# Sharing the sorted blocks of a tile-routed layer between both batches, and a last attention step without a running state

### What is the reference?

```python
q, k, v = [gelu(xn @ W1 + b1) @ W2 + b2 for q, k, v]      # xn = layernorm(x)
out = einsum(einsum(q, k) / scale * tril, v)
x = x + layernorm(out) * ln_w + ln_b
idx = argmax(einsum(pe, sign(tile_sigs)))                 # one of 8 tiles per position, the same in both batches
x = x + (einsum(layernorm(x), W) + b)[idx]                # only the chosen tile's product is kept
```

### What was edited?

- The sorted buffer has 39 blocks for both batches (46 before). Blocks are ordered by when they fill, so 17 need only the rows of the first six steps, 21 only those of the first seven, and the rest need all rows. A row of the buffer has 260 values (259 before).
- The tile numbers are read into TensorE registers in the fronts of steps 4 to 7, two ahead of each hidden product, and not ahead of each slot's product.
- The bias no longer has a matmul of its own: the last input column of each tile's weights is subtracted from the others and replaced by the bias, and the last value of each normalized row is a constant 1 (a normalized row sums to zero, so its last value is minus the sum of the others). GpSimd does this to each tile.
- The last step computes its scores between all chunks directly, and its four outputs need the state of the step before alone; it does no state update and no transposes of k.
- The routing has more, and larger, VectorE instructions, spread over steps 0 to 2; the step buffer xres has three copies; the rows of step 0 are scattered in iteration 2, with those of step 1.

```diff
-NSLOT = NJ + NT - 1
-SLOTS = NB * NSLOT
+ROW = C + 4
+SLOTS = NB * NJ + NT - 1
+FIRST = (STEPS - 2) * CH - NT + 1
+EARLY = (STEPS - 1) * CH - NT + 1
+CLASSES = PER
...
-        wf = sb("wf", [P, NT, 2, KC * C], F32R)
+        wf = sb("wf", [P, 2, KC, NT * C], F32R)
...
-            return [ring[2], w_ps][n % 2] if n < NSLOT else [o_ps[0], ring[2], o_ps[1], w_ps][n % 4]
-        def y_before(n):
+            return w_ps if n < 2 else [ring[2], w_ps][n % 2] if n < 8 else [ring[2], w_ps, o_ps[1], s_ps][n % 4]
...
+            for n in range(H_ROWS, SLOTS):
+                if n == FIRST:
+                    rows_there(LAST)
+                if n == EARLY:
+                    rows_there(STEPS)
                 if n == ALL_ROWS:
                     sp.wait_ge(sent[0], 16 * REUSED)
                 load_slot(n)
...
+            tiles = []
+            def tile_number():
+                n = len(tiles)
+                if n < SLOTS:
+                    if n == 0:
+                        te.wait_ge(rv, ROUTED)
+                    tiles.append(te.value_load(tile_i[0:1, n:n + 1], min_val=0, max_val=(NT - 1) * C))
             def front_h(s, ms, first):
                 for m in ms:
+                    if 4 <= s < 8:
+                        tile_number()
+                        tile_number()
...
-                front_ktok(s + 1)
-                if s + 1 == LAST:
-                    tile_weights(NT - 1)
-                front_scores(s + 1)
+                if s + 1 < LAST:
+                    front_ktok(s + 1)
+                    front_scores(s + 1)
+            def last_scores(j):
+                if j == 0:
+                    te.wait_ge(q_lo, 2 * STEPS)
+                    te.wait_ge(k_lo, 2 * STEPS)
+                    te.wait_ge(sc_mask, LAST)
+                elif j == 2:
+                    te.wait_ge(v_sum, 2 * STEPS - 1)
+                last = mm3(sc_bank[j], [[kT[:, a, k, cols(j)] for a in range(2)] for k in range(KC)],
+                           [[qT[:, a, k, j * P:GT] for a in range(2)] for k in range(KC)])
+                if j != 2:
+                    last.then_inc(scores, 1)
+            def last_state(c):
+                if c == 0:
+                    te.wait_ge(s_lo, splits_before(LAST, 0))
+                i = CH * LAST + c
+                if c != 2:
+                    te.wait_ge(o_cen, i - 1 if c < 2 else i - 2)
+                mm3(last_o[c][:, 0:C], [[qT[:, a, k, cols(c)] for a in range(2)] for k in range(KC)],
+                    [[state[:, a, k * C:k * C + C] for a in range(2)] for k in range(KC)], stop=False)
+            def last_out(c):
+                if c == 0:
+                    te.wait_ge(v_lo, 2 * STEPS)
+                    te.wait_ge(off_lo, 3)
+                    te.wait_ge(sc_lo, STEPS)
+                pairs = []
+                for j in range(c):
+                    at = off_at[j] + (c - j - 1) * P
+                    pairs.append([sc_off[:, a, at:at + P] for a in range(2)])
+                pairs.append([scT[:, a, cols(c)] for a in range(2)])
+                mm3(last_o[c][:, 0:C], pairs, [[vtok[:, a, j, :] for a in range(2)] for j in range(c + 1)], start=False
+                    ).then_inc(o_ready, 1)
             def slot_transposes(n):
                 te.wait_ge(xnb_done, n + 1)
-                if n >= 3:
-                    te.wait_ge(xb_lo, n - 2)
+                if n == 0:
+                    te.wait_ge(ones_set, 1)
+                if before(t_bank, n) is not None:
+                    te.wait_ge(xb_lo, before(t_bank, n) + 1)
                 elif n == 0:
-                    te.wait_ge(ktok_lo, 2 * STEPS)
-                elif n == 1:
                     te.wait_ge(v_sum, 2 * STEPS)
                 else:
-                    te.wait_ge(sc_mask, STEPS)
+                    te.wait_ge(off_lo, 3)
+                    te.wait_ge(diagonal, CH - 1)
                 for k in range(KC):
                     last = te.transpose(t_bank(n)[:, cols(k)], xn[:, n % CH, cols(k)], ident[:, :])
                 last.then_inc(xb_t, 1)
             def slot_products(n):
-                t = te.value_load(tile_i[0:1, n % NSLOT:n % NSLOT + 1], min_val=0, max_val=NT - 1)
+                t = tiles[n]
                 y = y_bank(n)[:, 0:C]
                 te.wait_ge(xb_lo, n + 1)
-                if y_before(n) is not None:
-                    te.wait_ge(y_done, y_before(n) + 1)
-                te.matmul(y, ones_r[:, :], bias_hl[:, bass.ds(t * C, C)], start=True, stop=False)
+                if before(y_bank, n) is not None:
+                    te.wait_ge(y_done, before(y_bank, n) + 1)
+                elif n == 0:
+                    te.wait_ge(wf_lo, NT)
+                elif n < 8:
+                    te.wait_ge(off_lo, 3)
+                    te.wait_ge(diagonal, CH - 1)
+                else:
+                    te.wait_ge(o_cen, CH * STEPS)
                 mm3(y, [[xb_all[:, n % XB, a, cols(k)] for a in range(2)] for k in range(KC)],
-                    [[wf[:, bass.ds(t, 1), a, k * C:k * C + C].rearrange("p t c -> p (t c)") for a in range(2)]
-                     for k in range(KC)], start=False).then_inc(y_ps, 1)
-            def slots(ns):
-                for n in ns:
-                    if n + 2 < SLOTS:
-                        slot_transposes(n + 2)
-                    slot_products(n)
+                    [[wf[:, a, k, bass.ds(t, C)] for a in range(2)] for k in range(KC)]).then_inc(y_ps, 1)
...
+            last_scores(0)
+            last_scores(1)
             slot_transposes(0)
+            last_scores(2)
+            last_scores(3)
+            last_state(0)
+            last_state(1)
+            last_state(2)
             slot_transposes(1)
-            back_chunk(LAST, 0)
-            te.wait_ge(rv, ROUTED)
-            te.wait_ge(wf_lo, NT)
-            te.wait_ge(bias_lo, NT)
-            for c in range(1, CH):
-                slots((2 * c - 2, 2 * c - 1))
-                back_chunk(LAST, c)
-            slots(range(2 * CH - 2, NSLOT))
-            te.wait_ge(o_cen, CH * STEPS)
-            slots(range(NSLOT, SLOTS))
+            slot_products(0)
+            last_out(0)
+            last_out(1)
+            last_out(2)
+            last_state(3)
+            slot_transposes(2)
+            last_out(3)
+            slot_transposes(3)
+            for n in range(1, SLOTS):
+                if n + 3 < SLOTS:
+                    slot_transposes(n + 3)
+                slot_products(n)
...
-                nc.scalar.activation(xn[:, n % CH, :], r[:, 0:C], ACT.Identity, bias=r[:, SHIFT:SHIFT + 1],
+                nc.scalar.activation(xn[:, n % CH, 0:C - 1], r[:, 0:C - 1], ACT.Identity, bias=r[:, SHIFT:SHIFT + 1],
...
+                link(nc.vector.tensor_tensor(held[:, :, :], incl[:, :, CH - 1:NJ:CH],
+                                             incl[:, :, NJ - 1:NJ].broadcast_to([P, NT, CLASSES]), ALU.add))
+                link(nc.vector.tensor_tensor(reaches[:, :, :, :],
+                                             held[:, :, :].unsqueeze(3).broadcast_to([P, NT, CLASSES, EDGES]),
+                                             edges[:, :, :].unsqueeze(1).broadcast_to([P, NT, CLASSES, EDGES]),
                                              ALU.is_gt))
-                link(nc.vector.tensor_reduce(nblk, blk_gt[:, :, :], AX_X, ALU.add))
-                link(nc.vector.tensor_tensor_scan(ends, keep8[:, :], nblk, 0.0, ALU.mult, ALU.add))
-                link(nc.vector.tensor_tensor(starts, ends, nblk, ALU.subtract))
+                link(nc.vector.tensor_reduce(sizes[:, 1:1 + CLASSES, :].rearrange("p c t -> p t c"),
+                                             reaches[:, :, :, :], AX_X, ALU.add))
...
+            def route_chosen():
+                link(nc.vector.tensor_tensor(
+                    chosen[:, :, :, :],
+                    sizes[:, 1:1 + 2 * CLASSES, :].unsqueeze(3).broadcast_to([P, 2 * CLASSES, NT, NJ]),
+                    onehot[:, :, :].unsqueeze(1).broadcast_to([P, 2 * CLASSES, NT, NJ]), ALU.mult))
+                link(nc.vector.tensor_reduce(mine[:, 0:2 * CLASSES, :],
+                                             chosen[:, :, :, :].rearrange("p a t j -> p a j t"), AX_X, ALU.add))
...
+            def tile_shifted(t):
+                pool.wait_ge(tile_in[t % 2], 16 * (t // 2) + 16)
+                w = tile_stage[t % 2]
+                for o in range(KC):
+                    nc.gpsimd.tensor_scalar(w[:, o, 0:C - 1], w[:, o, 0:C - 1], w[:, o, C - 1:C], None,
+                                            ALU.subtract).then_inc(tile_less, 1)
+                if t == 0:
+                    pool.wait_ge(bias_in, 16)
+                pool.wait_ge(tile_less, KC * t + KC)
+                nc.gpsimd.tensor_copy(w[:, :, C - 1], bias_c[:, t, :]).then_inc(tile_set, 1)
...
+            dve.wait_ge(fill, FILLS * LAST + 2)
+            nc.vector.memset(xn[:, :, C - 1:C], 1.0).then_inc(ones_set, 1)
+            last_masked(0)
```

(182 more changed lines are left out.)

279 lines of the change are left out of this document (152 added, 127 removed).

### Where does the old version spend its time?

The page is one execution under the profiler, slowest core; times in us unless marked ns, Lnnn a source line. Parts: engine busy times, 40 slices in busy tenths (PEclk is TensorE's granted clock), DMA queues, the critical chain, the costliest instruction groups (busy, mean ns, idle before and its releaser), DMA issues.

```text
span 353.6 us, 5924 instructions
## 1 busy us (share of the span) xinstructions
PE 308.6 (87%) x1938; PEld 269.8 (76%) x1938; DVE 257.6 (73%) x600; ACT 202.2 (57%) x370; POOL 190.1 (54%) x201
## 2 busy tenths in 40 slices
PE   5999997899999999999999999999885649788860
PEld 5789885788898898798889889888764549666640
DVE  4796599998888978888897897788966434544440
ACT  2685576469567747846956785666543235554410
POOL 4563245328617824951862692376076756656650
PEclk9699999999999999999999999999999787999995
DMA  8749930301200020020120020017421277111110
GB/s 228 233 137 254 271 101 0 95 0 64 93 2 30 30 95 30 32 95 2 60 67 27 31 65 0 17 45 217 131 77 50 75 221 240 49 64 65 50 63 0
DMA packets 25133, 30.09 MB, mean 85 GB/s; under 512 B 3138, under 2 KB 22864, under 8 KB 25040
## 3 DMA queue, kind: packets, MB, share of 16 engines
q1 hardware_dynamic: 15008, 14.24, 13.4%
q0 software_dynamic: 3824, 8.97, 7.4%
q10 hardware_dynamic: 6272, 6.50, 7.2%
HBM read 15.16 MB, written 16.37 MB: 89 GB/s over the span
## 4 chain that ended last, share of the span: by engine, by line
PE 53%; DVE 30%; issue 5%; DMA 2%; POOL 2%; another core or an unknown queue 2%; ACT 2%; SPq 1%; DVEq 0%; POOLq 0%
PE ring L382 23%; PE o_ps L382 9%; PE s_ps L382 5%; PE sc_ps L382 4%; DVE xres L852 4%; PE w_ps L382 3%; DVE ve L845 2%; DVE kT L792 2%; DVE hT L779 2%; DVE state L826 2%; DVE qT L785 2%; DMA hT<-position_table 2%; DVE xnT L993 2%; DVE cen L841 2%
## 5 line engine op out<-in xcount | busy, mean ns | idle before, releaser
L382 PE MATMUL ring<-xnT,w_sp 128*128 128x512 f32 x288 | 71.8, 400 | 0.6 <-DVE xnT L774 0.6
L382 PEld LDWEIGHTS ring<-xnT,w_sp 128*128 128x128 f32 x288 | 53.7, 192 | 12.6 <-DVE xnT L774 1.1
L382 PE MATMUL ring<-hT,w_sp 128*128 128x512 f32 x192 | 48.1, 399 | 3.2 <-DVE qT L785 1.6
L382 PEld LDWEIGHTS ring<-hT,w_sp 128*128 128x128 f32 x192 | 35.0, 189 | 13.7 <-DVE qT L785 4.7
L603 ACT ACTIVATE h<-ring,b_cols 128x512 f32<-128x512 f32 x48 | 32.9, 686 | 19.2 <-PE ring L382 18.8
L1118 POOL TENSOR_TENSOR xres<-ve,half 128x4 f32<-128x4 f32 (+2 forms) x9 | 8.6, 959 | 59.0 <-DVE ve L871 59.0
L1129 POOL DMA_INDIRECT sorted_rows<-xres,slot_i x32 | 31.9, 997 | 8.8 <-issue 5.9
L1108 POOL TENSOR_TENSOR vtok<-v,vtok 128x512 fp32r<-128x512 f32 x16 | 20.3, 1292 | 28.9 <-ACT vtok L626 28.9
L1102 POOL TENSOR_TENSOR hT<-h,hT 128x512 fp32r<-128x512 f32 x24 | 31.4, 1325 | 1.9 <-ACT hT L606 1.8
L1187 POOL DMA_INDIRECT out_dram<-slot_rows x24 | 23.6, 985 | 16.3 <-DVE slot_rows L999 9.2
L606 ACT CAST hT<-h 128x512 fp32r<-128x512 f32 x48 | 29.8, 621 | 1.5
(11 more groups left out here) (140 smaller groups left out, 681.1 us busy)
## 6 DMA issues: line engine op xcount, KB each, us to landing
sorted_rows<-blank ACTq DMA_DIRECT2D x1, 5957.0 KB, 26.3
xt<-x SPq DMA_DIRECT2D x8, 512.0 KB, 3.5
slot_rows<-sorted_rows SPq DMA_DIRECT2D x24, 129.5 KB
h<-sorted_rows SPq DMA_DIRECT2D x22, 129.5 KB
w_stage<-tile_w SPq DMA_DIRECT2D x8, 256.0 KB, 3.7
hT<-position_table POOLq DMA_DIRECT2D x1, 512.0 KB, 6.6
sorted_rows<-xres,slot_i POOLq DMA_INDIRECT x32
row_stage<-rows ACTq DMA_DIRECT2D x1, 384.0 KB, 7.6
```

Source lines behind the costliest of these rows:

```text
L382: last = te.matmul(o, lhs[k][a], rhs[k][c], start=start and k == 0 and i == 0, stop=stop and k == n - 1 and i == 2, skip_group_check=check)
```

### How long did it take before?

| | before |
|---|---|
| median of 3 runs | 355.08 us |
| profiled execution, its own time | 355.33 us |
| span of that execution | 353.6 us |
| busy, PE / DVE / ACT / POOL | 308.6 / 257.6 / 202.2 / 190.1 us |
| chain that ended last | PE 53%, DVE 30%, issue 5% |
| output scatters (46) | 23.6 + 22.1 us on POOL |
| granted TensorE clock, mean | 0.957 |

### Did it help?

Run time went up by 11.6%.

The changed kernel takes 398.02 us (median of 10 runs, 397.06 to 399.35) against 356.70 us for the kernel before on the same chips (10 runs, 354.95 to 359.15): a ratio of 1.116 (95% interval 1.112 to 1.120), 41 us slower. The profiled execution took 395.39 us, with a span of 393.5 us.

A forecast was written before the change was run, and what follows sets the result against it. TensorE was to bound the kernel to about 244 us, then GpSimd the tail: row scatters to 274 us, 36 x 1.28 = 46 us to 320, plus 8.1, 1.7 and 3 us: 333 us, 8 in 10 between 323 and 347.

The forecast's parts named there:

- The step that failed: In the TensorE-bound part: register reads, larger routing on VectorE and GpSimd's work on the weights add 3 us.
- the sum: Whole run: row scatters to 274 us, 36 slots to 320 us, the end about 330 us, plus 3 us: 333 us.
- The prediction's way to a slower kernel: Dense fronts: 39 reads at 0.7 us cost 27 us, GpSimd's work delays fronts: about 358 us; over 1% slower, chance 0.06.
- the last step: Start of the tail: three state round trips fall away, statistics done near 268 us, four row scatters to 274 us.
- the pace: Tail: GpSimd, no longer TensorE, sets it at 1.28 us a slot, 46 us for the 36 remaining slots.
- the two terms: The 3 us added in the TensorE-bound part, and the 46 us for the tail's 36 remaining slots.

### Why the prediction failed

The prediction was 333 us (323 to 347), clearly faster: the fronts, which TensorE bounds, were to stay as they were but for 3 us, and the tail was to take 25 us less. Measured was 398 us, 41 us slower than before.

**The step that failed** was "For the register reads, the larger routing on VectorE and the GpSimd work on the weights, all in the TensorE-bound part, I add 3 us". The fronts became 55.2 us longer: TensorE's last front product ends at 299.1 us, where it had ended at 243.9 us. The 3 us stood there without a working: the new GpSimd work, some 2 us for each tile, was taken as hidden on an engine with time to spare, and the sum did not ask what it stands behind in that engine's queue, nor who waits for it.

**The main cause** is the place of the weight shift in GpSimd's queue. In the kernel before, TensorE's transposes of the tiles never waited. Now they wait for GpSimd's shift, and GpSimd comes to it only behind work that needs VectorE's statistics: in five iterations those of the step after next, in the other two those of the finished rows of the step before. VectorE takes up either only after TensorE's own output of the current step's second chunk. TensorE stood idle for 42.3 us in seven such waits, and ran at a lower clock behind each: behind the first wait of 8.66 us, 5.7 us at 0.50, half its clock. With the shift moved to the head of the iteration for every tile, and nothing else changed, the kernel took 356.6 us, 41.4 us less, and the same as the kernel before (ratio 0.998, 0.995 to 1.002). With the shift left out altogether it took 357.1 us, so the work itself costs nothing that can be measured. And the kernel before, with no other change than that its weight transposes wait for the factor of the step after next, became 24 us slower.

**The reads of the tile numbers in the fronts** were not it. The prediction's way to a slower kernel had them cost 27 us and came to 358 us; put back to the slots, they gave back 3.3 us over three steps, and the kernel still took 394.6 us. That scenario named GpSimd's delay of the fronts as well, but had no price for it.

**Also within the 3 us**: the routing and the reads. With the shift at the head of the iteration for every tile, the fronts still end at 261.3 us, 17.4 us later than before. Two of the steps are 4.2 and 5.7 us longer than before (34.1 and 35.5 against 29.9 and 29.8 us, from one split of the scores to the next), and these hold the second and third part of the routing. VectorE in that kernel (start, us), two of the routing's instructions there, then PE in the same two steps:

```profile
82.72 1.98 DVE L1048 TENSOR_REDUCE mine<-w_stage 128x128 f32<-128x1024 f32 x1
...
122.64 1.44 DVE L1072 TENSOR_REDUCE tile_f<-w_stage 1x39 f32<-1x1248 f32 x1
```

```profile
95.36 1.68 PE L406 MATMUL ring<-hT,w_sp 128*128 128x512 f32 x6 [2.25 <-DVE hT L877]
...
129.10 5.49 PE L406 MATMUL ring<-hT,w_sp 128*128 128x512 f32 x12 [3.25 <-DVE hT L877]
```

In both steps TensorE waits for the low part of the hidden values, which VectorE makes (L877), and in VectorE's queue the routing stands right ahead of it, from 89.8 to 94.6 us and from 121.2 to 126.5 us. TensorE is idle for 4.1 and 3.2 us in these steps, against 0.2 and 0.3 us before, and behind the wait of 3.25 us its clock was 0.50 for 5.5 us. So the trace has the routing on the path; no run took it out, so that it causes all of these 10 us is not shown. Of the rest, 3.0 us lie in the step ahead of the two and 4.8 us behind them, where the reads stand.

**The tail: the last step was right, the pace was not.** The last row scatter was to end 30 us behind the fronts, with three slots out and 36 left; it ended 30.4 us behind them (329.5 less 299.1), with three slots out. For the 36 slots the sum had 1.28 us each, the time of a scatter and its issue on GpSimd, 46 us; 56.1 us were measured, from 329.8 to 385.9 us. The reading behind this was that TensorE had set the tail's pace, with a bias product and a read of the tile number for each slot, and that GpSimd would set it once they were gone. But GpSimd's scatters already came 1.29 us apart in the kernel before, as they do after the change, and what makes the mean longer (1.65 us before, which the prediction had read as 1.5 to 1.6, and 1.57 us after) are waits, most of them of 2.0 to 2.4 us, about once in five slots before and once in six after. The 0.7 us of waiting that the prediction charged to the read was idle time of the weight loads, which overlap TensorE's matmuls. The matmuls of the same bias products, in the kernel before from 255 us to the end, waited for VectorE above all (7.2 of 8.8 us, over 17):

```profile
L563 PE MATMUL ring<-bias_hl,ones_r 128*128 x17 | 7.2, 423 | 8.8 <-DVE slot_rows L999 5.3 <-DVE h L999 1.9 <-issue 1.3
```

The bias product and the read of the tile number did go, but the waits stayed: five of them make the 10 us. So the tail's gain of 15.3 us, of the 25 that the sum held, comes for the most part from seven slots fewer (an estimate, 7 x 1.6 = 11 us) and the shorter last step. With the products addressed by constants the mean was 1.47 us; what causes the waits is open.

With the two terms put right, 55 in place of 3 us for the fronts and 56 in place of 46 us for the 36 slots, the sum of 333 us becomes 395 us, near the measured 398 us. Without the waits for the shift, the gain of the tail (15 us) and the fronts' other losses (17 us) nearly cancel, which is why the kernel with the shift moved ahead only equals the one before.

### What carries over to other kernels?

Price a new instruction by what stands ahead of it in its engine's queue, not by its length or by that engine's idle time: 2 us of work for each of eight tiles, on an engine that was half idle, cost 41 us here, because the queue ahead of it waited for something that depends on the engine that waits for the work. Work whose input is there early belongs at the head of the iteration, ahead of the first wait that depends on the current one. And when a tail is to get faster by work taken off one engine, look first, row by row, at which engine already works back to back and where its gaps stand: here GpSimd did so in both kernels, and the gaps stayed when the work went.

### What did the hardware show that was not expected?

In the tail the engines that wait for TensorE's results are held up at regular distances. The timeline of all engines after, in one such place (start, us, instructions, idle time before):

```profile
350.57 0.96 PE L406 MATMUL ring<-wf,xnT 128*128 x6
...
351.37 0.38 PE L634 MATMUL ring<-ident,xn 128*128 128x128 f32 x2
...
356.35 0.42 DVE L1133 TENSOR_TENSOR slot_rows<-ring,slot_rows 128x256 f32<-128x256 f32 x1 [3.50 <-remote]
356.40 0.37 ACT L788 CAST xnT<-ring 128x256 fp32r<-128x256 f32 x1 [2.02 <-remote]
...
357.22 0.29 PEld L634 LDWEIGHTS ring<-ident,xn 128*128 128x128 f32 x2 [3.22 <-issue]
```

By the records, the product in the bank that VectorE reads at 356.35 us had ended at 351.5 us, and the transposes that ScalarE reads at 356.40 us at 351.8 us; both engines were released within 0.05 us of each other, by something that the profile can't name, and TensorE went on only then. This came back about every 9.8 us, once in six slots (GpSimd's scatters after such a wait start at 347.83, 357.57, 367.36 and 377.21 us). The ends of matmuls are modelled in the profile, so it can't be told whether the products or only their signals were late. In the kernel before GpSimd's scatters wait in the same way, every 8.4 us, once in five slots. With the products addressed by constants they got shorter and came about every 10.5 us, once in seven, but did not go; no run here shows the cause.
